# Attention and mixture of experts on one core: router products merged, score biases copied by ScalarE, and the order of five engines moved

## The chip, the core and the metric

One core of a Trainium2 chip runs the whole program. Its engines are TensorE (PE, matrix products into the PSUM banks), VectorE (DVE), ScalarE (ACT), GpSimd (POOL) and SyncE (SP, which here only issues DMA transfers). Each runs its own instructions strictly in order and waits for the others on semaphores. The metric is the device time of one execution in microseconds (us); lower is better.

## The reference

`x` is (16, 128, 128): 16 batches of 128 rows of 128 features. One layer of cross attention and one mixture of experts are added to it:

```python
scores = einsum('bhid,bhjd->bhij', Q, K) / sqrt(DH) + alibi_bias       # 16 heads of 8
x = x + (softmax(scores) @ V) @ Wo.T + bo                              # Q from layernorm(x), K and V from ctx
xf = layernorm(x)
shared = silu(xf @ Sg) * (xf @ Su) @ Sd
probs = softmax(xf @ Wr)                                               # 16 experts
cw = the two largest probs of a row, 0 elsewhere
routed = sum over experts e: (silu(xf @ Wg[e]) * (xf @ Wu[e]) @ Wd[e]) * cw[:, e]
x = x + routed + shared
```

The choice of the two experts must be the reference's. So the normalised rows and the weights Wr, Wg and Wu are each split into a rounded high part and a low part that holds the rest, and three of the four products of parts are summed (high by high, high by low, low by high).

## The kernel before

**Tiling.** The batches are taken in NG = 8 groups of two (NB = 2, T = 256 rows). A *step* works on four groups at a time: `step(f, a, p, q, abuf)` does the feed-forward part of group f, the attention of group a = f + 1, the projections of group p = f + 2 and the first layernorm of group q = f + 3. `run_steps` writes it seven times (f = 0; a loop of two steps that turns twice; f = 5, with no q; f = 6, with no p and no q). After that comes a tail with the feed-forward part of group 7 alone. In a step the routines of each engine stand in an order written out by hand; no scheduler moves anything.

**Feed-forward part of group f.** The 1024 features of the 16 experts are 8 *chunks* of 128, and the shared expert is the ninth (chunk 8). `up(f, c)` makes six products of 256 columns into a bank of `ps_up`, ACT takes `tanh` of it, DVE makes `gate` (L1082) and `hidden` (L1088) out of it. The chunk is then multiplied by the experts' weights, spread over the partitions in `crep`: this is `weigh_experts` on POOL (L1325), which works on pairs of chunks (pair 0 is chunks 0 and 1). Last, `down(f, chunks)` on PE (L554) adds the chunk's part of the output in `ps_m`. Most of `down(f, ...)` runs in the next step, as `late_down`.

**Where the experts' weights come from.** `x2n` (ACT, L776, one instruction per batch b) is transposed by `expert_in_T` (L487), copied by ACT to `x2_hi` (L783), and the rest goes to `x2_lo` (DVE, L1035). `router` (L494) makes the logits, six products of 16 columns. DVE then works through `router_max`, `router_shift` and `route(f, 0)` to `route(f, 6)`, whose last instruction writes `cw` (L1075). Between them stand the row maxima of the attention scores (`row_max`, L978) and the gates and hiddens. `weights_T` (PE, L502) transposes `cw`, `weights_copy` (ACT, L795) takes it out, and `spread_weights` (SP) writes it to DRAM (L252), waits, and reads it back in four DMAs of 256 KB (L258). The first two fill the half of `crep` that pairs 0 and 1 need (semaphore `s_crep[0]`), the other two the half for pairs 2 and 3 (`s_crep[1]`).

**Attention.** `scores(a, b, g)` makes four heads' scores (g = 0 to 3) of batch b in the bank `ps_s[g % 2]`. For g = 0 a product of 512 columns (L379) first puts the heads' distance biases there, and the scores of the heads are added to it. DVE takes the row maxima; they go through PE, ACT and a DMA into the operand of `scores_T`, whose exponentials ACT takes (L750). `project_out(a, 1)` (L481) ends the attention of a group; DVE adds it to the input (`residual1`, L1017) and takes the statistics of the second layernorm (L1022, L1029); POOL makes the inverse deviation of them (`inverse_deviation2(a, b)`, four small instructions, L1289 to L1297), and ACT makes `x2n` for the next step's feed-forward part.

**POOL's order in a step**: pairs 1, 2 and 3 of group f - 1, `add_bo`, `copy_ctx`, `inverse_deviation1(q)`, `inverse_deviation2(a, 0)`, pair 0 of group f, `inverse_deviation2(a, 1)`.

## Time and profile before

| | us |
|---|---|
| median of 3 runs (232.51 to 236.1) | 233.81 |
| the profiled execution, its own time | 234.2 |
| its span, first to last instruction | 232.4 |
| PE busy, x1938 | 214.3 |
| PE weight loads busy | 176.3 |
| DVE busy, x612 | 176.2 |
| ACT busy, x283 | 118.9 |
| POOL busy, x178 | 74.1 |

The page gives the busy time of each engine over the span. Its timeline lists instructions in order of start; in brackets is the idle time of the engine before one and what ended it. Products are pipelined, so PE's durations overlap: the time that one costs is the distance between two starts. PE's granted clock was 0.992 of full speed over the span.

### The profile page before, as it was taken

What the parts mean: (1) busy time and instruction counts of PE and PEld (TensorE: products, weight loads), DVE (VectorE), ACT (ScalarE), POOL (GpSimd) and SP (SyncE); (2) the same over time, 40 slices, a digit from 0 to 9 for tenths busy, and PEclk for the clock granted to TensorE, in tenths of its full rate; (3) what the DMA queues carried; (4) which work ended last, traced back from release to release, by engine and by line L of the source; (5) the groups of instructions that cost most, each with busy time, mean ns of one, the idle gap of its engine ahead of it and who ended that gap; (6) DMA issues with size and microseconds to landing.
All of it is one profiled execution on the core that took longest, in us unless ns stands there. A gap on an engine that the chain in (4) does not pass through costs nothing.

```text
span 232.4 us, 6077 instructions
## 1 busy us (share of the span) xinstructions
PE 214.3 (92%) x1938; PEld 176.3 (76%) x1938; DVE 176.2 (76%) x612; ACT 118.9 (51%) x283; POOL 74.1 (32%) x178
## 2 busy tenths in 40 slices
PE   2979876979999999999999999999999999989995
PEld 2767454866888878977897779878897789868884
DVE  4589646895799769986799579967985797664891
ACT  8467546276344754374436643663457335763310
POOL 2520025000680139111941086106800590046000
PEclk9999999799999999999999999999999999999999
DMA  4564288134303280327032621434124600350000
GB/s 158 155 112 151 80 125 295 59 93 119 68 19 88 59 200 3 104 52 188 16 103 49 150 53 56 89 95 116 37 72 97 158 0 4 95 116 0 1 25 23
DMA packets 13079, 20.24 MB, mean 87 GB/s; under 512 B 2800, under 2 KB 9440, under 8 KB 12544
## 3 DMA queue, kind: packets, MB, share of 16 engines
q1 hardware_dynamic: 12624, 18.77, 32.2%
q10 hardware_dynamic: 432, 1.19, 1.5%
q8 instruction: 12, 0.20, 0.4%
q14 instruction: 11, 0.09, 0.1%
HBM read 16.03 MB, written 3.78 MB: 85 GB/s over the span
## 4 chain that ended last, share of the span: by engine, by line
PE 53%; issue 14%; DVE 13%; DMA 9%; POOL 4%; ACT 3%; SPq 2%; DVEq 0%; ACTq 0%; POOLq 0%
PE ps_up L526 10%; PE ps_m L554 8%; PE ps_pv L459 5%; PE ps_up L531 4%; PE ps_st L440 4%; DVE nmax L978 4%; DMA stacks_sb<-qk_dram 4%; PE ps_s L382 3%; PE ps_pv L466 3%; POOL hid L1325 2%; DVE tg L1082 2%; PE ps_m L481 2%; DMA wd_sb<-in_wd 2%; PE ps_up L323 2%; DMA qk_dram<-qk_parts 2%
## 5 line engine op out<-in xcount | busy, mean ns | idle before, releaser
L978 DVE TENSOR_REDUCE nmax<-ps_s 128x4 f32<-128x512 f32 x64 | 42.7, 683 | 2.7 <-PE ps_s L382 2.1
L750 ACT ACTIVATE probs<-ps_st 128x512 f32<-128x512 f32 x64 | 36.8, 591 | 11.1 <-PE ps_st L440 10.7
L802 ACT ACTIVATE th<-ps_up 128x256 f32<-128x256 f32 x72 | 27.7, 384 | 26.9 <-PE ps_up L531 26.3
L554 PE MATMUL ps_m<-wd_sb,hid 128*128 128x128 f32 x288 | 40.3, 278 | 0.2 <-DVE hid L1224 0.2
L1082 DVE SCALAR_TENSOR_TENSOR tg<-th,ps_up 128x256 f32<-128x256 f32 x72 | 29.8, 414 | 13.2 <-ACT th L802 12.7
L1325 POOL TENSOR_TENSOR hid<-hid,crep 128x256 f32<-128x256 f32 x54 | 37.7, 728 | 0.2 <-issue 0.2
L554 PEld LDWEIGHTS ps_m<-wd_sb,hid 128*128 128x128 f32 x288 | 36.2, 191 | 1.1 <-DVE hid L1224 0.4
L1088 DVE TENSOR_TENSOR hid<-tg,ps_up 128x256 f32<-128x256 f32 x72 | 29.7, 413 | 1.0
L526 PE MATMUL ps_up<-x_hi,wg_hi 128*128 128x256 f32 x72 | 26.3, 365 | 1.4 <-ACT x_hi L783 1.0
L1289 POOL TENSOR_TENSOR ve<-mv,eps_sb 128x1 f32<-128x1 f32 x16 | 3.0, 189 | 70.5 <-DVE mv L1029 70.5
L440 PE MATMUL ps_st<-stacks_sb 98*128 98x128 f16 x256 | 24.9, 220 | 0.7 <-DMA stacks_sb<-nmT 0.5
L1281 POOL TENSOR_TENSOR ve<-mv,eps_sb 128x2 f32<-128x2 f32 x8 | 1.5, 194 | 65.7 <-DVE mv L939 65.7
L440 PEld LDWEIGHTS ps_st<-stacks_sb 98*128 98x128 f16 x256 | 17.4, 97 | 5.9 <-issue 1.8
L382 PE MATMUL ps_s<-stacks_sb 96*128 96x128 f16 x256 | 20.9, 222 | 0.2 <-DVE nmax L978 0.2
L531 PE MATMUL ps_up<-x_lo,wg_hi 128*128 128x256 f32 x72 | 20.6, 286 | 0.0
L526 PE MATMUL ps_up<-x_hi,wu_lo 128*128 128x256 f32 x72 | 20.5, 285 | 0.0
L531 PE MATMUL ps_up<-x_lo,wu_hi 128*128 128x256 f32 x72 | 20.4, 284 | 0.0
L526 PE MATMUL ps_up<-x_hi,wu_hi 128*128 128x256 f32 x72 | 20.4, 283 | 0.0
L526 PE MATMUL ps_up<-x_hi,wg_lo 128*128 128x256 f32 x72 | 20.3, 282 | 0.0
L382 PEld LDWEIGHTS ps_s<-stacks_sb 96*128 96x128 f16 x256 | 17.4, 99 | 3.6 <-DVE nmax L978 0.9
L459 PE MATMUL ps_pv<-probs,v_aug 128*32 128x384 f32 (+1 forms) x256 | 17.1, 385 | 0.5 <-ACT probs L750 0.5
L526 PEld LDWEIGHTS ps_up<-x_hi,wg_hi 128*128 128x128 f32 x72 | 13.8, 192 | 4.5 <-issue 1.6
(148 smaller groups left out, 436.4 us busy)
## 6 DMA issues: line engine op xcount, KB each, us to landing
crep<-cw_dram SPq DMA_DIRECT2D x28, 256.0 KB, 4.6
stacks_sb<-qk_dram SPq DMA_DIRECT2D x32, 128.0 KB, 3.3
qk_dram<-qk_parts SPq DMA_DIRECT2D x16, 128.0 KB, 1.8
out_y<-x_all SPq DMA_DIRECT2D x8, 128.0 KB, 4.5
wg_sb<-in_wgT ACTq DMA_DIRECT2D x1, 576.0 KB, 3.4
wu_sb<-in_wuT ACTq DMA_DIRECT2D x1, 576.0 KB, 5.0
wd_sb<-in_wd SPq DMA_DIRECT2D x1, 576.0 KB, 4.3
x_all<-in_x SPq DMA_DIRECT2D x2, 256.0 KB, 4.2
```

The lines of the kernel that those rows point to most:

```text
L382: last = mm(bank[:, o:o + P], qs[buf][0:ZROWS, h, b * P:(b + 1) * P], ks[buf][0:ZROWS, h, b * P:(b + 1) * P], start=(g > 0), stop=True, sk ...
L440: last = mm(bank[:, o:o + P], ks[buf][:, h, b * P:(b + 1) * P], qs[buf][:, h, b * P:(b + 1) * P], start=first, stop=True, skip_group_check ...
L459: last = mm(ps_pv[32 * c:32 * c + 32, r * 3 * P:(r * 3 + n) * P], v_aug[:, b, r, c, :], probs[:, b, h * P:(h + n) * P], start=True, stop=T ...
L526: mm(ps_up[c % 2][:, k, :], w[:, c, :], x2_hi[:], start=(k == 0 and n == 0), stop=False, skip_group_check=True)
L531: last = mm(ps_up[c % 2][:, k, :], hi[:, c, :], x2_lo[:], start=False, stop=True, skip_group_check=True)
L554: last = mm(ps_dn[:, b * P:(b + 1) * P], hid[:, buf, c, b * P:(b + 1) * P], wd_sb[:, c, :], start=(c == 0 and b == 0), stop=(c == SHARED), ...
L750: fn(probs[:, b, g * HG * P:(g + 1) * HG * P], scores_bank(a, g)[:], ACT.Exp).then_inc(exp_sb, 1)
L802: fn(th[:, c % 2, :], ps_up[c % 2][:, 0, :], ACT.Tanh, scale=0.5).then_inc(tanh_sb, 1)
L978: v.tensor_reduce(nmax[:, b, HG * g:HG * g + HG], ps_s[g % 2][:].rearrange("p (h j) -> p h j", h=HG), AX_X, ALU.max, negate=True).then_inc ...
L1082: v.scalar_tensor_tensor(out=tg[:, c % 2, :], in0=th[:, c % 2, :], scalar=1.0, in1=ps_up[c % 2][:, 0, :], op0=ALU.add, op1=ALU.mult).then_ ...
L1088: v.tensor_tensor(hid[:, buf, c, :], tg[:, c % 2, :], ps_up[c % 2][:, 1, :], ALU.mult).then_inc(hid_sb, 1)
L1325: g.tensor_tensor(hid[:, buf, c, :], hid[:, buf, c, :], crep[:, c, :], ALU.mult).then_inc(hc_sb, 1)
```

## The change

Five things are done. Line numbers in this section and in the diff are not the profile's.

1. The router's two weight parts stand side by side (`wr_parts`), so x2_hi meets both in one product of 32 columns and x2_lo meets the high part in one of 16: four products per step instead of six. DVE adds the two halves (`router_sum`) and the maximum and the shift read the sum.
2. For every a from 1 to 7 the bias product of `scores(a, b, 0)` is gone. ACT copies the biases into `ps_s[0]` (`seed_scores`, 128x512), for b = 0 in the step before, ahead of the last `attention_copy`; for b = 1 behind `x2_high`.
3. `project_out(f, 1)` moves from the end of a step to behind the first scores of the next one. Chunks 2 to 5 of `late_down` go forward: chunks 0 to 3 stand before `scores(a, 0, 2)`, chunks 4 and 5 between `expert_in_T` and `up(f, 0)`; 6 and 7 stay behind `up(f, 3)`.
4. POOL weighs pair 0 before `inverse_deviation2(a, 0)` and pair 1 before `inverse_deviation2(a, 1)`; pairs 2 and 3 stay in the next step. In the tail DVE weighs chunks 4 and 5 instead of 2 and 3, and POOL only pair 3.
5. ACT's `norm2(f, 0)` goes to the start of the next step, and both `qk_high` before `norm2(f, 1)`. On DVE `qk_low(p, 1)` goes before `x2_low`, `row_max(a, 1, 2)` behind `hidden(f, 2)`, and the first layernorm's instructions behind `route(f, 6)`.

```diff
-                else:
+                elif g > 0 or at_start(a):
                     pe.wait_ge(max_sb, n - 1)
-                if g == 0:
+                if g == 0 and not at_start(a):
+                    pe.wait_ge(seeds_sb, 2 * a - 1 + b)
+                elif g == 0:
                     mm(bank[:], dist16[:], slope_hi[:, 0:HG, :], start=True, stop=False, skip_group_check=True)
...
-                              start=(g > 0), stop=True, skip_group_check=True)
+                              start=(g > 0 and h == HG * g), stop=True, skip_group_check=True)
...
                 for b in range(NB):
-                    for n, (u, w) in enumerate(((x2_lo, wr_hi), (x2_hi, wr_lo), (x2_hi, wr_hi))):
-                        last = mm(ps_lg[:, b * E:(b + 1) * E], u[:, b * P:(b + 1) * P], w[:], start=(n == 0), stop=(n == 2))
+                    o = 2 * b * E
+                    mm(ps_lg[:, o:o + 2 * E], x2_hi[:, b * P:(b + 1) * P], wr_parts[:], start=True, stop=False, skip_group_check=True)
+                    last = mm(ps_lg[:, o:o + E], x2_lo[:, b * P:(b + 1) * P], wr_hi, start=False, stop=True, skip_group_check=True)
...
                 scores(a, 0, 0, abuf)
+                project_out(f, 1)
                 scores(a, 0, 1, abuf)
...
-                late_down(0)
-                late_down(1)
+                late_down(0, 1, 2, 3)
                 scores(a, 0, 2, abuf)
                 scores(a, 0, 3, abuf)
                 expert_in_T(f)
-                late_down(2)
+                late_down(4, 5)
...
+            def seed_scores(a, b):
+                act.wait_ge(max_sb, 2 * NHG * a + (NHG - 1 if b else -1))
+                if isinstance(a, int) and a == 1 and b == 0:
+                    act.wait_ge(bias_sb, 2)
+                fn(ps_s[0][:], bias_T[:, 0, :], ACT.Copy).then_inc(seeds_sb, 1)
...
             def step(f, a, p, q, abuf):
+                norm2(f, 0)
+                if p is not None: qk_high(p, 1)
+                if p is not None: qk_high(p, 0)
                 norm2(f, 1)
-                if p is not None: qk_high(p, 1)
                 x2_high(f)
-                if p is not None: qk_high(p, 0)
+                seed_scores(a, 1)
...
+            def router_sum(f):
+                dve.wait_ge(lg_mm, f + 1)
+                parts = ps_lg.rearrange("p (b n e) -> p b n e", b=NB, n=2)
+                v.tensor_reduce(lg[:], parts.rearrange("p b n e -> p b e n"), AX_X, ALU.add).then_inc(lg_sb, 1)
...
                 row_max(a, 0, 2)
+                if p is not None: qk_low(p, 1)
                 x2_low(f)
...
+                router_sum(f)
                 hidden(f, 1, 1 - abuf)
                 router_max(f)
-                row_max(a, 1, 2)
                 router_shift(f)
                 gate(f, 2)
                 hidden(f, 2, 1 - abuf)
+                row_max(a, 1, 2)
+                route(f, 0)
                 row_max(a, 1, 3)
...
                 if f is not None and not at_start(f):
-                    for pair in range(1, PAIRS):
+                    for pair in range(2, PAIRS):
                         weigh_experts(f - 1, pair, abuf)
...
                 if a is not None:
+                    if f is not None:
+                        weigh_experts(f, 0, 1 - abuf)
                     inverse_deviation2(a, 0)
                     if f is not None:
-                        weigh_experts(f, 0, 1 - abuf)
+                        weigh_experts(f, 1, 1 - abuf)
                     inverse_deviation2(a, 1)
```

POOL, in the step f = 5 between the copy of the context and the next step. `hid<-hid,crep x2` is one pair of chunks; ve, minus, rstd and nmr are `inverse_deviation2` of one batch. Before:

```order
L1318 COPY ctx_g<-ctx_all 128x256
L1289 TENSOR_TENSOR ve<-mv,eps_sb 128x1
L1290 TENSOR_TENSOR minus<-zero,mv 128x1
L1294 TENSOR_TENSOR rstd<-ve,neg_half 128x1
L1297 TENSOR_TENSOR nmr<-minus,rstd 128x1
L1325 TENSOR_TENSOR hid<-hid,crep 128x256 x2
L1289 TENSOR_TENSOR ve<-mv,eps_sb 128x1
L1290 TENSOR_TENSOR minus<-zero,mv 128x1
L1294 TENSOR_TENSOR rstd<-ve,neg_half 128x1
L1297 TENSOR_TENSOR nmr<-minus,rstd 128x1
L1325 TENSOR_TENSOR hid<-hid,crep 128x256 x6
```

and now:

```order
L1331 COPY ctx_g<-ctx_all 128x256
L1338 TENSOR_TENSOR hid<-hid,crep 128x256 x2
L1302 TENSOR_TENSOR ve<-mv,eps_sb 128x1
L1303 TENSOR_TENSOR minus<-zero,mv 128x1
L1307 TENSOR_TENSOR rstd<-ve,neg_half 128x1
L1310 TENSOR_TENSOR nmr<-minus,rstd 128x1
L1338 TENSOR_TENSOR hid<-hid,crep 128x256 x2
L1302 TENSOR_TENSOR ve<-mv,eps_sb 128x1
L1303 TENSOR_TENSOR minus<-zero,mv 128x1
L1307 TENSOR_TENSOR rstd<-ve,neg_half 128x1
L1310 TENSOR_TENSOR nmr<-minus,rstd 128x1
L1338 TENSOR_TENSOR hid<-hid,crep 128x256 x4
```

A pair now stands ahead of each of the two inverse deviations, and only two pairs follow.

PE, from the end of the step f = 5 into f = 6 (x2n is `expert_in_T`, wT,attnT is `project_out`, ps_m<-wd_sb,hid x2 is one chunk of `down`). Before:

```order
L329 MATMUL ps_st<-ident,xn 128x128 x2
L481 MATMUL ps_m<-wT,attnT 128x128
L205 REGISTER_ALU
L205 COMPARE_AND_BRANCH
L379 MATMUL ps_s<-slope_hi,dist 128x512
L382 MATMUL ps_s<-stacks_sb 128x128 x8
L338 MATMUL ps_st<-xnT,wT 128x256
L346 MATMUL ps_st<-ctx_all,wT 128x256
L554 MATMUL ps_m<-wd_sb,hid 128x128 x4
L382 MATMUL ps_s<-stacks_sb 128x128 x8
L487 MATMUL ps_st<-ident,x2n 128x128 x2
L554 MATMUL ps_m<-wd_sb,hid 128x128 x2
```

and now:

```order
L331 MATMUL ps_st<-ident,xn 128x128 x2
L207 REGISTER_ALU
L207 COMPARE_AND_BRANCH
L386 MATMUL ps_s<-stacks_sb 128x128 x4
L485 MATMUL ps_m<-wT,attnT 128x128
L386 MATMUL ps_s<-stacks_sb 128x128 x4
L340 MATMUL ps_st<-xnT,wT 128x256
L348 MATMUL ps_st<-ctx_all,wT 128x256
L559 MATMUL ps_m<-wd_sb,hid 128x128 x8
L386 MATMUL ps_s<-stacks_sb 128x128 x8
L491 MATMUL ps_st<-ident,x2n 128x128 x2
L559 MATMUL ps_m<-wd_sb,hid 128x128 x4
```

The bias product is gone, the output projection stands between two groups of scores, and four chunks instead of two are ahead of the transposes of x2n, two instead of one behind them.

## Rows read from the trace of the kernel before

**Rows 1.** The page: busy time of each engine.
```profile
PE 214.3 (92%) x1938; PEld 176.3 (76%) x1938; DVE 176.2 (76%) x612; ACT 118.9 (51%) x283; POOL 74.1 (32%) x178
```
**Rows 2.** Windows: length, then busy (count) PE, PEld, DVE, ACT, POOL, clock, DMA.
```profile
38.00:62.40 24.40, 21.32 (x188) 16.83 (x189) 17.79 (x71) 13.95 (x33) 4.61 (x14) 0.93 0.39 105
110.90:135.30 24.40, 23.92 (x230) 20.33 (x231) 19.99 (x74) 12.81 (x33) 9.69 (x23) 1.00 0.34 85
```
**Rows 3.** Timeline of PE (start, duration), bias product and router in one step.
```profile
116.44 0.39 PE L379 MATMUL ps_s<-slope_hi,dist 128*128 128x512 f16 x1
116.67 0.61 PE L382 MATMUL ps_s<-stacks_sb 96*128 96x128 f16 x8
...
117.37 0.28 PE L494 MATMUL ps_st<-wr_hi,x_lo 128*128 128x16 f32 x1
...
118.06 0.36 PE L526 MATMUL ps_up<-x_hi,wg_hi 128*128 128x256 f32 x1
```
**Rows 4.** Timeline of PE, end of that step.
```profile
134.42 0.38 PE L329 MATMUL ps_st<-ident,xn 128*128 128x128 f32 x2
134.95 0.49 PE L481 MATMUL ps_m<-wT,attnT 128*128 128x128 f32 x2
```
**Rows 5.** Timeline of DVE: the experts' weights of groups 0, 2, 3, 4, 6.
```profile
50.89 0.21 DVE L1075 TENSOR_TENSOR cw<-pr,rest 128x32 f32<-128x32 f32 x1
...
100.19 0.21 DVE L1075 TENSOR_TENSOR cw<-pr,rest 128x32 f32<-128x32 f32 x1
...
124.73 0.22 DVE L1075 TENSOR_TENSOR cw<-pr,rest 128x32 f32<-128x32 f32 x1
...
149.41 0.22 DVE L1075 TENSOR_TENSOR cw<-pr,rest 128x32 f32<-128x32 f32 x1
...
197.29 0.22 DVE L1075 TENSOR_TENSOR cw<-pr,rest 128x32 f32<-128x32 f32 x1
```
**Rows 6.** Tile crep: second of four reads, groups 2 and 4: issue; time to landing.
```profile
L258 SPq DMA_DIRECT2D crep<-cw_dram x1: 532/532/532, 105.2 to 105.2; - x1
...
DMA to landing us min/median/max: 4.2/4.2/4.2
...
L258 SPq DMA_DIRECT2D crep<-cw_dram x1: 536/536/536, 154.2 to 154.2; - x1
...
DMA to landing us min/median/max: 4.0/4.0/4.0
```
**Rows 7.** Timeline of POOL: pair 0 and the inverse deviations, two steps.
```profile
110.67 1.41 POOL L1325 TENSOR_TENSOR hid<-hid,crep 128x256 f32<-128x256 f32 x2
112.04 0.19 POOL L1289 TENSOR_TENSOR ve<-mv,eps_sb 128x1 f32<-128x1 f32 x1
...
134.06 0.19 POOL L1289 TENSOR_TENSOR ve<-mv,eps_sb 128x1 f32<-128x1 f32 x1 [7.54 <-DVE mv L1029]
...
135.22 1.41 POOL L1325 TENSOR_TENSOR hid<-hid,crep 128x256 f32<-128x256 f32 x2
```
**Rows 8.** Timeline of DVE from x_lo to the experts' weights, one step.
```profile
114.91 0.42 DVE L1035 TENSOR_TENSOR x_lo<-ps_st,x_hi 128x256 fp32r<-128x256 f32 x1
...
116.35 0.42 DVE L1082 SCALAR_TENSOR_TENSOR tg<-th,ps_up 128x256 f32<-128x256 f32 x1 [0.21 <-ACT th L802]
...
117.14 0.48 DVE L961 SCALAR_TENSOR_TENSOR qk_parts<-ps_st,bqk_sb,qk_parts 128x256 f16<-128x256 f32 x1
...
119.78 0.18 DVE L1041 TENSOR_REDUCE lmax<-ps_st 128x2 f32<-128x32 f32 x1
120.17 0.69 DVE L978 TENSOR_REDUCE nmax<-ps_s 128x4 f32<-128x512 f32 x1 [0.21 <-PE ps_s L382]
...
123.90 0.48 DVE L931 BATCH_NORM_STATS2 stats<-x_all 128x6 f32 x2
```
**Rows 9.** Timeline of ACT and PE, first step: x2n and its transposes.
```profile
38.99 0.48 ACT L776 ACTIVATE x2n<-x_all,nmr,rstd 128x128 f32<-128x128 f32 x1
...
39.53 0.44 PE L487 MATMUL ps_st<-ident,x2n 128*128 128x128 f32 x2 [1.06 <-ACT x2n L776]
```

More of the change, by code:

```diff
@@ L594, in first @@
                 project_x(2)
-                project_out(0, 1)
             def step(f, a, p, q, abuf):
@@ L681, in spread @@
                 last.then_inc(spread_mm, 1)
+            project_out(f, 1)
             keep_clock(6, ps_st[1][:, 0:P])
-            down(f - 1, (0, 1), 1 - last, f)
-            down(f - 1, (2, 3), 1 - last, by_dve=2)
+            down(f - 1, range(4), 1 - last, f)
+            down(f - 1, (4, 5), 1 - last, by_dve=2)
             expert_in_T(f)
@@ L691, in _ @@
             up(f, 2)
-            down(f - 1, (4,), 1 - last, by_dve=2)
             up(f, 3)
-            down(f - 1, (5,), 1 - last, by_dve=2)
+            down(f - 1, (6,), 1 - last, by_dve=2)
             up(f, 4)
-            down(f - 1, (6,), 1 - last, by_dve=2)
             weights_T_twice(f)
@@ L857, in second_half @@
                 values_copy(a, 1)
+                if p is not None: seed_scores(p, 0)
                 attention_copy(a, 1)
@@ L1227, in _ @@
             hidden(f - 1, 8, 1 - last)
-            weigh_late(2)
-            weigh_late(3)
+            weigh_late(4)
+            weigh_late(5)
             x2_low(f)
             gate(f, 0)
+            router_sum(f)
             router_max(f)
@@ L1362, in _ @@
             run_steps(pool, step)
-            for pair in range(2, PAIRS):
-                weigh_experts(NG - 2, pair, (NG - 2) % 2)
+            pool.wait_ge(s_crep[1], 32 * (NG - 2) + 32)
+            weigh_experts(NG - 2, PAIRS - 1, (NG - 2) % 2)
 def kernel(x, ctx_1024, L0_xattn_Wq, L0_xattn_bq, L0_xattn_Wk, L0_xattn_bk, L0_xattn_Wv, L0_xattn_bv, L0_xattn_Wo,
```

59 lines of the change are left out of this document (27 added, 32 removed).

## The prediction

> **What bounds the kernel now.** I read the page's busy times first. PE is busy for 214.3 of 232.4 us, DVE for 176.2, ACT for 118.9, POOL for 74.1 [rows 1]. Busy shares don't say who is waited for, so I read the windows step by step: in a middle step of 24.40 us PE is busy for 23.92 at full clock, in the first step for 21.32 of 24.40 with the granted clock at 0.93 [rows 2]. So PE bounds the middle steps, with little idle time, and less work on PE should help, unless a dependency becomes longer than PE's own work. A step repeats, so such a dependency has to be a loop from one step into the next. I looked for one through the things that move, in the timelines of DVE, POOL, SP and PE: the experts' weights.
>
> The loop of today is this. The weights `cw` of group 2 are done at 100.19 + 0.21 = 100.40, those of group 3 at 124.95, those of group 4 at 149.63 [rows 5]. From 100.40 the second read of `crep`, which completes the half that pairs 0 and 1 need, lands at 105.2 + 4.2 = 109.4, 9.0 us later; for group 4 it is 154.2 + 4.0 = 158.2, 8.6 us later [rows 6]. POOL starts pair 0 only at 110.67, because it makes the first inverse deviation before it [rows 7]. So the landing delays nothing today: it has about 1.3 us of slack. That slack is what step 4 of the change spends.
>
> **What the change gives PE.** The bias product costs 116.67 - 116.44 = 0.23 us [rows 3]; 14 of them go: 3.2 us. The six router products take 118.06 - 117.37 = 0.69, 0.115 each [rows 3]; two go, in 8 groups: 16 x 0.115 = 1.8 us. That 32 columns cost more than 16 I take as nothing: columns are few in both, and the products with 256 columns are started nearly as close together. The wait of `project_out` for its ScalarE copy (two transposes start at 134.42, the projection at 134.95, so at most 0.53 less their own work, about 0.3 [rows 4]) is filled with scores, 7 times: 2.0 us. In all 7.0 us, if PE stays the bound. The Trainium skill, "TensorE: Matmul & The Clock Gate", section "Wait — 56ns, not 53.3ns?", gives a floor of about 25 ns between starts for products this small; by it two router products would be worth 0.05 us a group and PE's gain 5.6 us. The row with 0.115 each decides.
>
> **What it adds.** ACT gets 14 copies of 128x512. They stand where ACT has room: it is busy for 12.81 of 24.40 us [rows 2]. The copy for b = 0 stands ahead of `attention_copy`, which waits for PE anyway; the one for b = 1 stands between `x2_high` and `tanh(f, 0)`, while PE makes `up(f, 0)`. I cost them at nothing; without that cover each would be a row-wide copy in front of a tanh. `router_sum` reads 64 numbers a partition. Between a reduction of 32 numbers (0.18) and one of 512 (0.69 [rows 8]) it is nearest the first; I take 0.17 of issue distance.
>
> **The moves, around one loop.** In the changed order POOL waits for the landing, then does pair 0, `inverse_deviation2(a, 0)`, pair 1 and `inverse_deviation2(a, 1)`, and only then ACT can make the second half of x2n. From rows of today:
> - `cw` to landing: 8.8, the mean of 9.0 and 8.6. The same transfers go out behind the same neighbours in SP's queue.
> - pair 0: 112.04 - 110.67 = 1.37. Inverse deviation: 135.22 - 134.06 = 1.16. Pair 1: 1.37 [rows 7].
> - second inverse deviation to `x_lo`: 114.91 - 112.04 = 2.87 [rows 7, 8], through ACT, the transposes and x2_hi.
>
> Sum 15.57, against 114.91 - 100.40 = 14.51 today: **1.06 us later**. The statistics come in time: mean and variance of batch 0 are ready at 134.06, those of batch 1 by 112.04 [rows 7], before POOL asks for them in the new order. PE does not hide this delay, though it has two more chunks of `down` ahead of the transposes.
>
> From `x_lo` to `cw` DVE is serial, 124.95 - 114.91 = 10.04 today [rows 5, 8]. Out go one `qk_low` (0.39 of its 0.48, the rest overlaps its neighbour), the statistics (0.40 of their 0.48), and two idle stretches of 0.21, for a tanh that a moved `qk_low` now covers and for scores that stand earlier on PE [rows 8]. In come the sum, 0.17, and about 0.3 for instructions that now stand directly behind the one they wait for (gate and hidden, maximum and shift, two route steps). 10.04 - 0.39 - 0.40 - 0.42 + 0.47 = 9.30: **0.74 us shorter**.
>
> The loop then takes 15.57 + 9.30 = 24.87. PE's own work would be a step of about 23.4, so the loop decides. Today the six laps from group 0 to group 6 take 197.51 - 51.10 = 146.41 [rows 5], 24.40 each. Changed: five laps of 24.87 and the last, without `qk_low`, of 24.48: 148.83, **+2.4**.
>
> **The ends.** In the first step ACT's second x2n starts at 38.99, and PE is idle for 1.06 before its transposes [rows 9]. It now has one x2n and two `qk_high` in front of it, about 0.4 each: x_lo of group 0 is 1.2 later; DVE's shorter path gives back 0.9: +0.3. The path into the tail repeats the POOL order: +0.2. In the tail PE has two router products (0.23) and two chunks of `down` less behind the transposes; the chunks are partly in gaps, and I take 0.5 for them: -0.7.
>
> Sum: 2.4 + 0.3 + 0.2 - 0.7 = +2.2 against the profiled execution of 234.2 (span 232.4 and 1.8 around it): 236.4. That execution was 0.4 above the median, so **236.0 us**.
>
> **The rivals.**
> - **A, the forecast**: the loop through crep and POOL closes at 24.87 a lap. Each 0.1 us in the landing (8.6 to 9.0 here) or in DVE's path moves the time by 0.6; with 0.4 either way on a lap, 233.5 to 239. Chance 0.55.
> - **B, PE stays the bound**: the landing comes over 1.3 us sooner after `cw` than today, or DVE's path is that much shorter. Then all of PE's 7.0 us count, less 1.2 in the first step and about 0.7 for waits that stay: 233.8 - 5.1 = 228.7. For it: PE has 23.92 of 24.40 busy, and the DMA queue is less crowded when `qk_low` comes earlier. Against it: the landing is 8.6 to 9.0 after `cw` in both rows, and nothing in that chain is removed. The Trainium skill, "DMA: Bandwidth & Descriptors", section on the fixed cost, fits a transfer as 2.0 us plus bytes over 436 GB/s. By that fit 256 KB would land after 2.6 us, the lap would be 23.3 and B would win. The trace disagrees: 4.2 and 4.0 [rows 6]. Chance 0.20.
> - **C, the clock**: PE now waits about 1 us at the transposes of every step. In the first step today an idle stretch of 1.06 there is followed by a granted clock of 0.93 over that window [rows 2, 9], which is 0.07 x 24.4 x 2 = 3.4 us at the lower level, 1.2 instead of 2.4 GHz, worth up to 1.7 us. If that happened in each of six steps it would be 10 us, in half of them 5, on top of A in part: 239 to 246, say 242. It decides from the point where the wait at the transposes reaches that of the first step. Against it: the other steps have no second wait right behind. The skill's page on the clock gate, section "HAM oscillation", says that a wait in each turn of a loop can bring the clock down in every turn; by it the upper figure holds. The trace shows one such wait only. Chance 0.12.
> - **D, gains and losses cancel**: DVE's path shortens by 0.3 more, laps come to 24.2 to 24.6, and the time is 231 to 234. Chance 0.13.
>
> **How the numbers follow.** The time is A's. A change of 2% is 4.7 us, about what a measurement of this kernel can tell from no change. Faster than 229.1: 0.12, more than half of B. Slower than 238.5: the upper end of A, 0.09, and C, 0.11: 0.20. Between: 0.68. The range leaves out some of B and of C: 229.3 to 240.0.
>
> **What would show it.** In the changed trace: PE's transposes of x2n wait for ACT, about 1 us a step, and ACT for POOL's nmr; POOL's pair 0 starts at the landing of crep's second read and the first inverse deviation right behind it; `cw` to `x_lo` is 15.6 and `x_lo` to `cw` 9.3; `cw` of groups 0 and 6 lie 148.8 apart. If POOL still waits for the statistics ahead of pair 0, or PE is idle for under 0.5 us a step, A is wrong and B or D holds. A granted clock below 0.97 in middle steps shows C.

## The result, and the profile after

The changed kernel takes **237.88 us** (median of 15 runs, 236.64 to 240.3), the kernel before 234.33 in runs on the same chip (232.51 to 236.15): ratio **1.0159, 95% interval 1.0135 to 1.0182**, slower by 3.7 us. The forecast was 236.0 with a range of 229.3 to 240.0. The profiled execution has a span of 236.5 where before had 232.4, so the traces hold 4.1 us to account for. The granted clock, taken over the whole execution, was 0.978 in the profiled one; three of the 15 had a value as low as that, four 0.986, eight 0.992 or 0.993 and none more.

Three numbers of each trace do this: when `cw` of group 0 is done (the start), how far `cw` of groups 0 and 6 lie apart (six laps), and what is left to the end.

| | start | six laps | rest | span |
|---|---|---|---|---|
| before | 51.10 | 146.41 | 34.89 | 232.4 |
| changed | 52.95 | 148.69 | 34.86 | 236.5 |
| difference | +1.85 | +2.28 | -0.03 | +4.1 |
| forecast | +0.3 | +2.4 | -0.5 | +2.2 |

The timeline of DVE has the rows (start, duration) that answer to [rows 5]; here are groups 0, 2, 3, 4 and 6.

```profile
52.73 0.22 DVE L1086 TENSOR_TENSOR cw<-pr,rest 128x32 f32<-128x32 f32 x1
...
102.67 0.21 DVE L1086 TENSOR_TENSOR cw<-pr,rest 128x32 f32<-128x32 f32 x1
127.56 0.22 DVE L1086 TENSOR_TENSOR cw<-pr,rest 128x32 f32<-128x32 f32 x1
152.89 0.21 DVE L1086 TENSOR_TENSOR cw<-pr,rest 128x32 f32<-128x32 f32 x1
...
201.43 0.21 DVE L1086 TENSOR_TENSOR cw<-pr,rest 128x32 f32<-128x32 f32 x1
```

The page's chain that ended last, by engine. Before, PE had 53% of it.

```profile
PE 29%; DMA 23%; DVE 19%; POOL 9%; issue 9%; ACT 7%; SPq 3%; DVEq 0%; ACTq 0%; POOLq 0%
```

**The loop.** POOL's timeline, then PE's and DVE's, in the step that answers to [rows 7] and [rows 8].

```profile
111.75 1.41 POOL L1338 TENSOR_TENSOR hid<-hid,crep 128x256 f32<-128x256 f32 x2 [5.99 <-DMA crep<-cw_dram]
113.12 0.19 POOL L1302 TENSOR_TENSOR ve<-mv,eps_sb 128x1 f32<-128x1 f32 x1
...
114.24 1.41 POOL L1338 TENSOR_TENSOR hid<-hid,crep 128x256 f32<-128x256 f32 x2
115.61 0.19 POOL L1302 TENSOR_TENSOR ve<-mv,eps_sb 128x1 f32<-128x1 f32 x1
```
```profile
117.38 0.44 PE L491 MATMUL ps_st<-ident,x2n 128*128 128x128 f32 x2 [0.39 <-ACT x2n L781]
```
```profile
118.45 0.42 DVE L1043 TENSOR_TENSOR x_lo<-ps_st,x_hi 128x256 fp32r<-128x256 f32 x1 [0.41 <-ACT x_hi L788]
```

Read it downwards from `cw` at 102.88. Pair 0 waits for the landing, 8.87 later, and takes 1.37; then come the inverse deviation (1.12), pair 1 (1.37), the second inverse deviation, and x_lo 2.84 after its start. The whole is 118.45 - 102.88 = **15.57**, and x_lo to `cw` is 127.78 - 118.45 = **9.33** for 9.30. That the first is the forecast's number to the hundredth is luck of this lap: the six laps have 14.78 to 15.89 there, on average 1.0 more than before (1.06 was forecast), and 9.27 to 9.66 from x_lo to `cw`, on average 0.63 less (0.74 was forecast). POOL never waited for the landing before; now the page's waits have this row (total, times, longest):

```profile
POOL hid L1338 <- DMA crep<-cw_dram: 29.8, 5, 6.3
```

**The first step** is where the forecast went wrong. ACT and PE, to be held against [rows 9]; then windows (length, busy PE, PEld, DVE, ACT, POOL, clock, DMA share).

```profile
37.89 1.16 ACT L829 ACTIVATE wd_sb<-wd_sb 128x1152 f32<-128x1152 f32 x1 [1.68 <-DMA wd_sb<-in_wd]
38.96 0.48 ACT L781 ACTIVATE x2n<-x_all,nmr,rstd 128x128 f32<-128x128 f32 x1
39.34 0.82 ACT L737 ACTIVATE qk_parts<-ps_st,bqk_sb 128x256 f16<-128x256 f32 x2
40.05 0.48 ACT L781 ACTIVATE x2n<-x_all,nmr,rstd 128x128 f32<-128x128 f32 x1
```
```profile
40.59 0.69 PE L491 MATMUL ps_st<-ident,x2n 128*128 128x128 f32 x2 [1.79 <-ACT x2n L781]
```
```profile
38.00:62.40 24.40, 21.47 (x173) 17.41 (x170) 17.48 (x65) 13.86 (x32) 3.19 (x9) 0.79 0.40 106
```
```profile
38.00:41.00 3.00, 1.00 (x10) 0.54 (x7) 1.43 (x3) 2.54 (x5) 1.59 (x6) 0.90 0.70 231
41.00:50.00 9.00, 8.53 (x46) 7.75 (x45) 6.26 (x17) 2.93 (x8) 0.00 (x0) 0.50 0.27 66
50.00:62.00 12.00, 11.53 (x118) 8.89 (x117) 9.40 (x44) 8.39 (x19) 1.20 (x3) 0.97 0.41 102
```

PE idles 1.79 where it idled 1.06 before. Then the granted clock is 0.50, the level of 1.2 GHz, from 41 to 50. In the profiled execution of the kernel before that level ends by 44:

```profile
41.00:44.00 3.00, 3.00 (x18) 2.63 (x17) 1.96 (x7) 0.77 (x2) 0.00 (x0) 0.50 0.00 0
44.00:50.00 6.00, 5.30 (x49) 4.39 (x48) 5.90 (x22) 3.04 (x8) 0.00 (x0) 0.97 0.37 100
```

### The profile page after: what moved, and what is told of

Its sections match the earlier page's. It is cut to its first block, busy times and chain, and to the rows that moved or that the text cites. A ratio compares the mean times of both kernels' runs of the same rounds, so it can differ in the third digit from the quotient of the medians.

```text
span 236.5 us, 6044 instructions
## 1 busy us (share of the span) xinstructions
PE 213.6 (90%) x1908; PEld 175.7 (74%) x1908; DVE 177.2 (75%) x620; ACT 127.2 (54%) x297; POOL 73.9 (31%) x178
## 4 chain that ended last, share of the span: by engine, by line
PE 29%; DMA 23%; DVE 19%; POOL 9%; issue 9%; ACT 7%; SPq 3%; DVEq 0%; ACTq 0%; POOLq 0%
DMA crep<-cw_dram 9%; DVE nmax L986 7%; PE ps_up L531 7%; POOL hid L1338 6%; DMA cw_dram<-cwT 5%; PE ps_m L559 5%; DMA stacks_sb<-qk_dram 4%; DVE tg L1093 4%; PE ps_up L536 3%; ACT x2n L781 2%; DVE hid L1099 2%; PE ps_up L325 2%; DMA wd_sb<-in_wd 2%; PE ps_pv L463 2%; PE ps_st L491 2%
## 5 line engine op out<-in xcount | busy, mean ns | idle before, releaser
L531 PE MATMUL ps_up<-x_hi,wg_hi 128*128 128x256 f32 x72 | 26.9, 373 | 1.9 <-DVE hid L1099 1.0
L386 PE MATMUL ps_s<-stacks_sb 96*128 96x128 f16 x256 | 23.5, 226 | 1.5 <-DVE nmax L986 1.3
L531 PEld LDWEIGHTS ps_up<-x_hi,wg_hi 128*128 128x128 f32 x72 | 14.2, 197 | 5.1 <-DVE hid L1099 3.0
L781 ACT ACTIVATE x2n<-x_all,nmr,rstd 128x128 f32<-128x128 f32 (+1 forms) x16 | 7.9, 492 | 14.3 <-POOL nmr L1310 14.3
```

The costliest lines, as they stand in the source:

```text
L386: last = mm(bank[:, o:o + P], qs[buf][0:ZROWS, h, b * P:(b + 1) * P], ks[buf][0:ZROWS, h, b * P:(b + 1) * P], start=(g > 0 and h == HG * g ...
L531: mm(ps_up[c % 2][:, k, :], w[:, c, :], x2_hi[:], start=(k == 0 and n == 0), stop=False, skip_group_check=True)
```

## The experiments

Ratios are to the kernel before, run on the same chip (interval in brackets). "Start", "laps" and "rest" are the columns of the table above, from the run's own profiled execution. Laps of one execution scatter by a few tenths to 1.5, in one trace by more, so medians and ratios carry the verdicts. "At full clock" is said of executions whose granted clock was 0.998 or more over the whole execution; it is on record for every execution of these runs.

### First group: undo the two suspects

**Experiment 1: POOL and down as before**, inside the changed kernel. The chunks of `down` that follow, and those of the tail, go back with them.

```diff
-                        weigh_experts(f, 0, 1 - abuf)
                     inverse_deviation2(a, 0)
-                        weigh_experts(f, 1, 1 - abuf)
+                        weigh_experts(f, 0, 1 - abuf)
                     inverse_deviation2(a, 1)
...
-                late_down(0, 1, 2, 3)
+                late_down(0)
+                late_down(1)
```

> The changed kernel with one part undone: POOL again makes the first inverse deviation, pair 0, the second inverse deviation and only in the next step pairs 1 to 3, and PE's chunks of down (with DVE's two late chunks in the tail) stand where they stood before. The router, the bias copies and DVE's order stay changed. Theory of the loop: from cw to x_lo is again 14.5 (the changed kernel has 15.57), x_lo to cw stays 9.3, a lap is 23.8, six laps 143 instead of 148.7, and the first step stays 1.85 late: 237.9 - 5.7 = 232.2, ratio to the kernel before 0.985 to 0.995. Rival, that the extra time of the laps comes from somewhere else (the bias copies on ACT or the sum on DVE): six laps stay at 148 and the time at 237 to 238. Second rival, that PE's own work then bounds: a lap of 23.4 and 230.

Measured: 235.62, ratio 1.0074 (1.0043 to 1.0105); start 53.18, laps 146.69, rest 35.2. The laps lose 2.0 of the 2.3, so what they gained came from the order of POOL or the chunks placed to suit it; experiments 10 and 13 tell the two apart. But the laps stop at 24.45, about the old 24.40, not at 23.8, and the time at 235.6, not at 232.2: `cw` to x_lo is 14.21 to 15.06, and x_lo to `cw` 9.34 to 10.16 where the expectation had 9.3. POOL's row shows what is last now: the statistics of the attention output, not the landing.

```profile
111.56 0.19 POOL L1308 TENSOR_TENSOR ve<-mv,eps_sb 128x1 f32<-128x1 f32 x1 [6.24 <-DVE mv L1043]
```
```profile
113.30 0.29 DVE L1031 TENSOR_TENSOR x_all<-ps_m,xb 128x128 f32 x1 [1.21 <-PE ps_m L485]
...
114.51 1.29 DVE L992 TENSOR_REDUCE nmax<-ps_s 128x4 f32<-128x512 f32 x2 [0.37 <-issue]
```

From the residual of batch 1 at 113.30 DVE works almost without a gap to `cw` at 127.06. That stretch hangs on PE's `project_out`, and DVE's list in it did not get shorter by what PE saved. (This is read from the trace; no run isolates it.)

**Experiment 2: ScalarE's first step as before.**

```diff
                 x_T(2)
+                norm2(0, 0)
                 act.wait_ge(s_wd, 16)
...
+                if at_start(f): norm2(f, 1)
                 if p is not None: qk_high(p, 1)
                 if p is not None: qk_high(p, 0)
-                norm2(f, 1)
+                if not at_start(f): norm2(f, 1)
```

> The changed kernel with ScalarE's order of the first step put back: the first half of x2n ahead of the copy of wd, the second directly behind it, and the two halves of q and k after them. All other steps as in the changed kernel. Theory (the start was late because PE was idle for 1.79 us in front of its transposes and the granted clock then stayed at 0.50 for ten microseconds): the idle stretch is again about 1.1 us, the granted clock is back at full by 44 to 45 us, cw of group 0 is done 1.5 to 1.8 us earlier, near 51.3, and the time is 1.5 to 1.8 lower: 236.2, ratio 1.008. Rival, that the start was late by the order on DVE (the moved gate and scores) and the clock is chance: cw of group 0 only 1.1 earlier or less, the clock still at 0.50 past 46 us, ratio 1.011 or more.

Measured: 236.00, ratio 1.0074 (1.0035 to 1.0112), start 51.20. The start is back by 1.75 and the median by 1.9. The clock part of the expectation missed: it was 0.53 from 41 to 44 and still 0.67 from 44 to 50. The profiled execution, 238.56, lies well above the median, so its laps (150.79) are not used. The twelve executions show what the clock is worth in one and the same kernel: four at full clock took 234.40 to 234.59, five at 0.993 took 235.82 to 236.80.

**Experiment 3: put eight idle transposes into the idle stretch, and nothing else.**

```diff
+                if at_start(f): keep_clock(8)
                 expert_in_T(f)
```

> The changed kernel with eight transposes of the identity on PE in front of the transposes of x2n, in the first step alone: they do nothing but fill the idle stretch of 1.79 us. x_lo of group 0 comes as late as in the changed kernel (41.7). Theory of the clock: the granted clock stays at full in the first step, PE's work of about 10 us there runs at 2.4 instead of 1.2 GHz, cw of group 0 is 1.0 to 1.8 us earlier and the ratio to the kernel before is 1.008 to 1.012. Rival, that DVE's and ScalarE's order sets the first step and the slow PE is hidden behind them: cw of group 0 stays at 52.7 to 53.0 although the clock is at full, ratio 1.016.

Measured: 235.78, ratio 1.0080 (1.0046 to 1.0113). x_lo is as late as in the changed kernel, 41.75 for 41.73, and yet the start is 50.74: x_lo to `cw` takes 8.99 instead of 11.22. The stretch is filled only in part: PE still idles 1.08 behind the transposes. The laps of this execution (237.69, above the median) are 150.38, the same loop with other scatter.

```profile
38.00:50.00 12.00, 9.03 (x81) 7.36 (x80) 9.61 (x32) 7.19 (x17) 1.70 (x6) 1.00 0.36 111
```

The low clock cost 2.2 in the trace and 1.9 by the ratios (0.0079 of 234). This is the step of the forecast that failed, shown. The late x2n was not free either: in the traces of experiments 13 and 16, which have the kernel before's order in the first step and full clock there, the start is 49.77 and 49.59, about 1.0 earlier than here.

Sorted by the granted clock of each execution, the medians are (number of executions in brackets; those of the kernel before are from the four groups that ran beside the experiments):

| granted clock | kernel before | changed kernel | experiment 3 |
|---|---|---|---|
| 0.998 to 1.00 | 233.19 (53) | none | 235.64 (10) |
| 0.991 to 0.993 | 234.88 (43) | 237.45 (8) | none |
| 0.985 to 0.986 | none | 237.94 (4) | 236.68 (2) |
| 0.978 to 0.979 | 236.52 (8) | 239.21 (3) | none |

Read across, the change costs 2.6 and 2.7 where both kernels have the clock, and 2.5 at full clock, with experiment 3 standing in for the changed kernel. (The runs of a row are from different chips, whose medians for the kernel before at full clock lie within 233.17 to 233.43.) Read down, the kernel before is 1.7 slower at 0.99 than at full clock and 3.3 slower at 0.978. The changed kernel never ran at full clock in 15 executions, the kernel before did in half of its own. That accounts for about the last 1 us of the loss.

**Experiment 4: both undone, and the copy of wd out of the way** (it goes behind the first bias copy of step 0). Experiment 1's edit is in it too; here is the rest.

```diff
                 x_T(2)
-                act.wait_ge(s_wd, 16)
-                fn(wd_sb[:], wd_sb[:], ACT.Copy, scale=0.5).then_inc(wd_half, 1)
+                norm2(0, 0)
...
                 seed_scores(a, 1)
+                if at_start(f):
+                    act.wait_ge(s_wd, 16)
+                    fn(wd_sb[:], wd_sb[:], ACT.Copy, scale=0.5).then_inc(wd_half, 1)
```

> Both undone together, and the copy of wd on ScalarE moved behind the first bias copy of the first step, so that neither half of x2n waits for the transfer of wd. If the two terms add: six laps of 23.8 to 23.9 (the first theory), the first step at 51 or earlier, since both halves of x2n are ready before 38.9 where the changed kernel has the second at 40.5: 237.9 - 5.7 - 2.5 = 229.7, range 228 to 231.5, ratio 0.98. If the laps turn to PE's own work: 228. If the moved copy of wd delays the first tanh (1.2 us on ScalarE) and with it the steps: 231 to 232.

Measured: 232.87, ratio 0.9965 (0.9931 to 1.0000); start 48.81, laps 146.72, rest 35.2. That is above the range I gave: the start came out better than expected, the laps again not below 24.45. What PE saves is idle time now: it is busy for 23.05 of 24.00 here, for 23.62 in the same window of the kernel before.

```profile
98.00:122.00 24.00, 23.05 (x217) 19.27 (x218) 19.95 (x70) 13.52 (x33) 9.86 (x22) 1.00 0.35 87
```

### Second group: each part alone, on the kernel before

**Experiment 5: POOL's order with the moved chunks** (the reverse of experiment 1's edit).

> The kernel before with one part of the change alone: POOL's order (pair 0, first inverse deviation, pair 1, second inverse deviation), with the chunks of down on PE and DVE's late chunks in the tail placed to suit it. Theory of the loop: cw to x_lo is 15.5 as in the changed kernel and x_lo to cw stays at the 10.0 to 10.2 of the kernel before; a lap is 25.6, six laps 153.5 instead of 146.4, and the time 234.3 + 7 = 241, ratio 1.025 to 1.035. The first step keeps its start, so nothing else is lost. Rival, that the loop through crep explains only the difference between the changed kernel and the first experiment (2.0 us in all): laps of 24.7 to 24.8 and a ratio of 1.008 to 1.012.

Measured: 240.33, ratio 1.0224 (1.0158 to 1.0291): 5.2 slower. The sum of the loop said 7; the rival said 2 to 3. Its profiled execution was disturbed (244.0), but in four of its laps `cw` to x_lo is a plain 15.14 to 15.61 where before has 14.1 to 14.7. The loop holds, with three quarters of its forecast price, and by this part alone the change loses more than it loses in all. With six executions, 238.62 to 244.01, the size is rough.

**Experiment 6: the bias copies.** PE's side is shown in part; ACT's copies come with it as in the change.

```diff
-                if g == 0:
+                if g == 0 and not at_start(a):
+                    pe.wait_ge(seeds_sb, 2 * a - 1 + b)
+                elif g == 0:
                     mm(bank[:], dist16[:], slope_hi[:, 0:HG, :], start=True, stop=False, skip_group_check=True)
```

> The kernel before with the bias copies alone: ScalarE copies the first heads' biases into the score bank, and PE leaves out 14 products of 0.23. If PE's work bounds the steps: six laps 2.8 shorter, 143.6, ratio 0.987. If the laps are set by a chain that runs through DVE as well (the first experiment had six laps of 146.7 though PE had 0.7 to 1.0 less to do in each): 146.0 to 146.4, ratio 0.997 to 1.002. If the copy in front of the first tanh delays it: laps over 24.5, ratio 1.003 or more.

Measured: 235.04, ratio 1.0022 (0.998 to 1.0063). PE makes 14 products of 0.23 less, ACT 14 copies more, and the time does not follow.

**Experiment 7: the router's merged product and DVE's sum.**

```diff
+                    mm(ps_lg[:, o:o + 2 * E], x2_hi[:, b * P:(b + 1) * P], wr_parts[:], start=True, stop=False, skip_group_check=True)
+                    last = mm(ps_lg[:, o:o + E], x2_lo[:, b * P:(b + 1) * P], wr_hi, start=False, stop=True, skip_group_check=True)
...
+                router_sum(f)
                 router_max(f)
```

> The kernel before with the router's merged product and DVE's sum of the halves alone. PE has two products of 0.115 less in each group, DVE has one more reduction, 0.13 to 0.2, between the router and cw. If PE bounds: six laps 1.4 shorter, ratio 0.994. If DVE's path from x_lo to cw is on the chain: x_lo to cw is 10.2 to 10.4 instead of 10.0 to 10.2 and six laps are 0 to 1.2 longer, ratio 1.000 to 1.005; this is what I expect.

Measured: 236.84, ratio 1.0103 (1.0051 to 1.0156); x_lo to `cw` 10.47, 10.79, 10.00 and 10.56 in groups 1 to 4 where before has 10.25, 10.21, 10.04 and 10.20; rest 35.2 for 34.9. Twice the loss I expected. The trace has x_lo to `cw` of group 0 at 11.29 under a lower clock, but that is not why the median is late: four of the six executions ran at full clock and took 236.23 to 236.85, where the kernel before at full clock took 232.84 to 233.74 beside them. Those 3.2 us are more than the sum's own 0.13 to 0.2 in eight groups; where the rest goes is open.

**Experiment 8: the second output projection moved.**

```diff
                 scores(a, 0, 0, abuf)
+                project_out(f, 1)
                 scores(a, 0, 1, abuf)
...
                 if q is not None: project_x(q)
-                project_out(a, 1)
```

> The kernel before with the second output projection moved behind the first scores of the next step, and nothing else. If PE bounds, its wait of about 0.3 a step is gone: six laps 1.8 shorter, ratio 0.992. If the laps go through DVE, which needs the projection for the residual and the statistics of batch 1: the residual comes no earlier, or up to 0.3 later, and six laps are 0 to 1.8 longer, ratio 1.000 to 1.008.

Measured: 234.88, ratio 1.0028 (0.9991 to 1.0064), laps 147.36. No gain from PE's shorter wait; six of the twelve executions ran at full clock and took 233.42 to 235.15.

So the three parts that take work or waiting from PE, 7.0 by the forecast's count, gain nothing one by one. Each of them also adds or moves something elsewhere (ACT's copies, DVE's sum, the projection that DVE's residual needs), so these runs don't price PE's work alone; experiment 11 does. The fifth part, the new order on ACT and DVE in the middle steps, was never run by itself.

### Third group: what sets the laps

**Experiment 9: the kernel before with the copy of wd moved**, here behind the second `qk_high` of the first step.

> The kernel before with one thing moved on ScalarE: the copy of wd, which waits for its transfer until 37.9, stands behind the second qk_high of the first step, so that neither half of x2n waits for it. In the fourth experiment the same move gave an x_lo of group 0 at 39.71, the granted clock at full from 38 on, and cw of group 0 at 48.81, against 40.42 and 51.10 in the kernel before. If the first step's clock is worth what those rows say: cw of group 0 at 48.8 to 49.2, laps unchanged at 146.4, time 2.0 to 2.3 lower, ratio 0.990 to 0.992, so the fourth experiment's gain is all from this and none from the change under study. If the laps of the fourth experiment are shorter for the change's own sake: ratio here 0.999 or more.

Measured: 232.97, ratio 0.9941 (0.9915 to 0.9968); start 49.31, laps 146.32. Experiment 4's gain was that of its start: 0.9965 there, 0.9941 here, intervals that overlap. And the start's gain is the clock's: eleven of the twelve executions ran at full clock, with a median of 232.94, and the kernel before at full clock took 233.19.

**Experiment 10: crep read in pairs**, in the changed kernel.

```diff
-                for part in range(2):
+                for c0, n0, done in ((0, 2, s_cpair), (2, 2, s_crep[0]), (4, 4, s_crep[1])):
...
-                if pair in (0, PAIRS // 2):
-                    pool.wait_ge(s_crep[2 * pair // PAIRS], 32 * f + 32)
+                if pair == 0: pool.wait_ge(s_cpair, 32 * f + 32)
+                if pair == 1: pool.wait_ge(s_crep[0], 32 * f + 32)
+                if pair == PAIRS // 2: pool.wait_ge(s_crep[1], 32 * f + 32)
```

> The changed kernel with the first half of crep read as two pairs of 128 KB reads in place of one pair of 256 KB, pair 0's chunks first, and POOL's pair 0 waiting for its own 128 KB reads alone. Nothing leaves the kernel, two more reads are issued a step. Theory of the loop: pair 0 starts 0.5 to 0.9 earlier after cw than the 8.87 of the changed kernel, cw to x_lo falls from 15.4 to 15.9 to 14.7 to 15.0, and with the first step as it is (cw of group 0 at 52.9) the time falls by 3 to 4 to the 234 to 235.6 of the first experiment, ratio 1.003 to 1.009. Rival, that reads are bound by what all of them move and not by size: pair 0 starts no earlier, or later for the two more issues, ratio 1.014 to 1.025.

Measured: 232.51, ratio 0.9927 (0.9888 to 0.9966): 5.4 below the changed kernel, more than I expected, though nothing is computed less. Laps are 144.25, or 24.04 each. Pair 0 starts 108.25 - 100.51 = 7.74 after `cw` (8.87 in the changed kernel):

```profile
100.30 0.21 DVE L1087 TENSOR_TENSOR cw<-pr,rest 128x32 f32<-128x32 f32 x1
```
```profile
108.25 1.42 POOL L1340 TENSOR_TENSOR hid<-hid,crep 128x256 f32<-128x256 f32 x2 [4.86 <-DMA crep<-cw_dram]
```

**Experiments 11 and 12: less PE, less DVE**, both from experiment 4's kernel. The first leaves out one of the six products of `up`, so its output is less exact; the second takes each row maximum over the first 32 columns of a head only.

```diff
                     for n, w in enumerate(weights):
+                        if (k, n) == (1, 1): continue
```

> The fourth experiment's kernel with one of six products in each up left out (x_hi by the low part of the up weights; the output is less exact): 0.12 less on PE in 9 chunks, 1.05 a step, nothing less on any other engine. If the chain that sets the laps of 24.45 runs mostly through PE: laps shorter by 0.8 to 1.05, six laps 140.5 to 142, ratio to the kernel before 0.965 to 0.975. If it runs mostly through DVE: six laps 144.5 to 146.5, ratio 0.985 to 0.996.

Measured: 230.33, ratio 0.9817 (0.9759 to 0.9874), start 50.62, laps 145.43, rest 34.3.

```diff
-                v.tensor_reduce(nmax[...], ps_s[g % 2][:].rearrange("p (h j) -> p h j", h=HG), AX_X, ALU.max,
+                v.tensor_reduce(nmax[...], ps_s[g % 2][:].rearrange("p (h j) -> p h j", h=HG)[:, :, 0:32], AX_X, ALU.max,
```

> The fourth experiment's kernel with every row maximum on DVE taken over the first 32 of 128 columns of each head (the softmax is shifted by another number): each of 8 in a step falls from 0.68 to about 0.25, and DVE has 3.4 less a step, PE as before. If DVE's serial stretch from the residual of batch 1 through x_lo to cw is on the chain: x_lo to cw shorter by 1 or more, laps 23.5 or less, six laps under 141, ratio under 0.975. If PE's own order sets the laps: six laps 145 to 146.7, ratio 0.99 to 0.997.

Measured: 229.25, ratio 0.9785 (0.9712 to 0.9858), start 48.48, laps 142.49, rest 36.5; x_lo to `cw` is 7.9 to 8.1 for 9.35 to 10.15, but from the second lap on `cw` to x_lo takes 15.6 to 16.3 for 14.2 to 15.1.

Against experiment 4's 0.9965, taking about 1.05 a step from PE alone is worth 0.0148 of the time, 3.5 us, and taking about 3.2 a step from DVE (64 maxima, 25 us in all) is worth 0.0180, 4.2 us. Their intervals overlap, with five and four executions, so the two can't be told apart; both are clear of experiment 4. The laps of single traces say less: experiment 11's six are 1.3 shorter with one odd first lap of 25.07, without which the other five are 2.1 shorter, 0.4 each. So neither engine sets the laps by itself. Of each microsecond taken from PE about 0.4 comes back (3.5 of 8.4), of each taken from these maxima on DVE about 0.2 (4.2 of 25). The two halves of a lap show the handover: what DVE saves behind x_lo returns in part as a longer way from `cw` to x_lo. Both ratios lie between the values that the two theories gave, experiment 12's just above the 0.975 of DVE's.

### Fourth group: control, sum, and the router once more

**Experiment 13: crep in pairs, in the kernel before** (experiment 10's edit).

> The kernel before with the reads of crep in pairs, as in the sixth to eighth group of runs on the changed kernel, and nothing else. In the kernel before, POOL starts pair 0 behind the first inverse deviation and 1.3 us after the landing. Theory of the loop: an earlier landing changes nothing: six laps 146 to 146.8, ratio 0.998 to 1.002. Rival, that smaller reads help the other transfers too (the shift rows wait in the same queue): laps of 24.1, ratio 0.992 or less; two more issues in that queue could also cost up to 0.5 %.

Measured: 233.06, ratio 0.9967 (0.9937 to 0.9996). The same edit is worth 0.8 where the landing has slack and 5.4 where the loop runs through it. The edit changes no engine's order and no chunk in either kernel, so this is the plainest proof of the loop. Laps of 147.31 show no gain (one of them has 25.63); the start was 49.77 with the clock at full in the first step, though that step's code is the old one: in this kernel the clock there differs between executions.

**Experiment 14: pairs, and experiment 4's start, in the changed kernel.**

> The changed kernel with both shares of the loss taken away: the reads of crep in pairs, and ScalarE's first step with both halves of x2n ahead of q and k and the copy of wd behind the first bias copy. If they add: six laps 144.2 as with the pairs alone, cw of group 0 at 48.8 to 49.3 instead of 51.6, so 232.5 - 2.5 = 230.0, ratio 0.980 to 0.984. If the earlier start is eaten by the laps, as its own profile shows for the second experiment: 231.5 to 232.5, ratio 0.988 or more.

Measured: 230.39, ratio 0.9845 (0.9801 to 0.9890); start 49.82, laps 144.23, rest 34.85. The two shares add, just above the 0.980 to 0.984 that I expected; the start kept some low clock (0.86 from 38 to 50).

**Experiment 15: the same with the router as before.**

> The kernel of the run above with the router as in the kernel before: six products in a group and no sum on DVE. If the sum lies on DVE's path and that path is on the chain: x_lo to cw 0.13 to 0.2 shorter, six laps 0.8 to 1.2 shorter and the tail 0.2 to 0.3, ratio 0.004 to 0.006 below that run. If PE's 0.23 a group is worth as much: the same ratio within 0.002. If PE decides: 0.004 above it.

Measured: **228.13, ratio 0.9761 (0.9720 to 0.9803)**, 5.5 below the kernel before and the best of all. Start 48.67, laps 142.85, rest 34.6; x_lo to `cw` is 8.98 to 9.33 after the first step where experiment 14 has 9.11 to 9.67. Without the sum DVE has 0.13 to 0.2 less on its stretch, and that is worth more than PE's two products. The ratio falls by 0.0084 where 0.004 to 0.006 was expected; part of that is the clock, for five of its six executions ran at full clock and three of experiment 14's. Full clock against full clock it is 228.06 for 229.75, 1.7 less, and the traces have 1.38 in the laps and 0.27 in the rest.

```profile
48.46 0.21 DVE L1084 TENSOR_TENSOR cw<-pr,rest 128x32 f32<-128x32 f32 x1
...
191.30 0.22 DVE L1084 TENSOR_TENSOR cw<-pr,rest 128x32 f32<-128x32 f32 x1
```

**Experiment 16: the kernel before with its first idle stretch filled** (four transposes).

> The kernel before with four transposes of the identity on PE in front of the transposes of x2n in the first step, filling its idle 1.06 us. x_lo of group 0 stays at 40.4. If the low clock from 40.9 to 44.3 in the kernel before costs time: x_lo to cw of group 0 falls from 10.68 to 9.0 to 10.0, the ratio is 0.993 to 0.997. If it is hidden: ratio 0.999 to 1.001.

Measured: 234.50, ratio 1.0014 (0.998 to 1.0047). In the profiled execution, at full clock, x_lo to `cw` of group 0 is 9.72 instead of 10.68, but the median doesn't move. The executions say why: the fill did not keep the clock. Six of the twelve ran at full clock (median 233.70) and six at 0.991 to 0.993 (235.04), about as the kernel before does (15 of the 23 beside it at full clock, median 233.28). So this run can't show that the low clock is hidden; by these medians it costs the kernel before more than 1 us whenever it comes.

## Why the prediction was right or wrong

- **Which way, and by what: right.** Rival A was the case. The loop closes through the landing, pair 0, an inverse deviation and pair 1: 15.57 and 9.33 for 15.57 and 9.30 in the lap shown. Six laps grew by 2.28 for 2.4; the traces of experiments 2 and 3, with the same loop, have 150.79 and 150.38, so that close a match is partly luck. The forecast's sign of being wrong, PE idle for under 0.5 a step, did not come by PE's whole idle time, which is 24.80 - 24.03 = 0.77 in the window below. But the waits for x2n that it had in mind are 0.33 to 0.52, half of the 1 us that it named.

```profile
113.60:138.40 24.80, 24.03 (x231) 20.08 (x228) 20.27 (x75) 14.20 (x34) 9.36 (x21) 1.00 0.31 83
```

- **The step that failed is "The ends", first step, +0.3; it measured +1.85.** Its first half was right: x_lo of group 0 is 1.3 later (1.2 forecast). Its second half counted on getting 0.9 back through DVE's shorter list. Experiment 3 shows that list at full clock: x_lo to `cw` is 8.99 for the kernel before's 9.7 to 10.0. But PE was at 1.2 GHz until 50, and the interval became 11.22. The term put the clock at nothing. Over all executions (the table behind experiment 3) the change costs 2.5 to 2.7 at equal clock, not far from the forecast's +2.2. The rest of the 3.7 is that the changed kernel paid for the low clock in every execution and the kernel before in half of them. I had the row, 1.06 idle with a clock of 0.93 [rows 2, 9], and used it only in rival C for all middle steps. There the clock stays at 1.00. I never asked what 1.2 more would do in the one step where the row stood.
- **Rival C did not happen in the middle steps**: none of any trace here has a clock under 0.9 on its page. "HAM oscillation", the section of the Trainium skill's "TensorE: Matmul & The Clock Gate" that I weighed for it, describes a loop whose clock falls in every turn, but behind DMA waits of several microseconds. Waits of 0.33 to 0.52, or the 1 us that I forecast, are not that case, and the section gave no ground for the upper figure.
- **The tail, -0.5, measured -0.03.** The parts alone say why: the rest is 34.6 with POOL's order and chunks alone and 35.2 with the router alone, for 34.9 before. The chunks gave 0.3 of their 0.5. The router, put down as a gain of 0.23 for PE, was a loss of 0.3 through DVE's sum.
- **Rival B's condition and its price did not belong together.** In experiment 10 pair 0 starts at its landing, 7.74 after `cw` in the lap shown, 0.9 to 1.3 sooner than the landings of [rows 6]. That is near B's condition, and the time falls to 232.5, not to 228.7: "all of PE's 7.0 us count" was wrong. PE was 98% busy in the middle steps [rows 2], and still the parts that relieve it gained nothing in experiments 6 to 8, and a saving on PE alone came back at 0.4 in experiment 11. High occupancy was no proof that PE bounds; it shares the chain with DVE.
- **What can be told apart.** The forecast called 2%, 4.7 us, about the least that a measurement of this kernel can tell from no change. The result's interval is 0.24% either way, 0.55 us.
- **The transfer.** The trace's 4.2 and 4.0 decided against the fit of 2.0 us plus bytes over 436 GB/s in the Trainium skill's "DMA: Bandwidth & Descriptors", section "Anatomy of one DMA — SWDGE (gpsimd) path". The fit is for transfers that GpSimd issues; SyncE issues these. By it halving a read is an estimated 0.3. POOL's start moved by 8.87 - 7.74 = 1.1.
- **PE's price of a product** held: four router products lie 0.115 apart, with 32 columns too.

## What to carry to other kernels

When a change spends slack, name every loop that shares the resource and test the edit that restores the slack: here splitting one transfer turned a loss of 1.6% into a gain. Time saved on a 98% busy engine comes back only in part, here about 0.4 of it, while another engine's serial stretch follows; time added to that stretch can cost its full length in every lap. And where a trace already shows the clock falling at one place, a change there must be priced over many executions, by how often and how long the clock falls in them, and not from one trace.

## What the runs showed of the hardware

**The low clock can outlast an idle stretch by far, and the stretch's length does not foretell it.** In the changed kernel 1.79 us of idle in front of PE's transposes was followed by 9 us at 0.50, though PE was busy for 8.53 of them. But experiment 10, with the same first step and 1.69 of idle, has 0.92 from 44 to 50, and experiment 13, with 1.05, has no low clock, where the kernel before with 1.06 has 3 us of it. Experiment 11 idles there only for 0.37, 0.20 and 0.56, in three pieces, and still has 0.50. From 44 to 50, in the order 10, 13, 11:

```profile
44.00:50.00 6.00, 5.02 (x47) 4.23 (x46) 5.42 (x19) 2.54 (x7) 0.00 (x0) 0.92 0.25 67
```
```profile
44.00:50.00 6.00, 4.43 (x41) 3.29 (x40) 5.86 (x29) 3.81 (x9) 0.00 (x0) 1.00 0.37 100
```
```profile
44.00:50.00 6.00, 6.00 (x34) 5.16 (x35) 5.04 (x23) 2.17 (x7) 0.00 (x0) 0.50 0.20 45
```

What does differ from kernel to kernel is how often it comes. Of the executions of the changed kernel and of experiments 1 and 10, which keep ScalarE's order of its first step, 1 in 39 ran at full clock; of the kernel before 53 in 104; of experiment 3, with eight transposes more, 10 in 12; of experiment 9, with the copy of wd moved, 11 in 12. What decides it in a single execution, no run here shows.

**Two reads of 128 KB serve a waiting engine sooner than two of 256 KB, by 1.1 us in the laps compared.** Time to landing of the reads of crep issued from 101 to 205 in experiment 10, where four of six a step are 128 KB, and of the 256 KB reads from 100 to 170 in the changed kernel:

```profile
DMA to landing us min/median/max: 2.8/3.4/4.9
```
```profile
DMA to landing us min/median/max: 3.6/4.6/5.5
```

**Why executions of one kernel differ by 3 us** is first of all the low clock, which every trace here that has it shows in the first step: the kernel before took 232.27 to 235.19 in 53 executions at full clock, 233.75 to 235.87 in 43 at 0.991 to 0.993 and 235.73 to 237.11 in eight at 0.978. A second source can be the transfer of the attention shifts (`nmT`). In experiment 16, whose middle steps are those of the kernel before, one lap takes 25.98 where the others take 23.90 to 24.69, and PE waits 1.3 for `nmT` in it. In experiment 6's profile PE waits for it three times between 51 and 215, in the kernel before twice in the whole span, 0.5 in all:

```profile
PE ps_st L442 <- DMA stacks_sb<-nmT: 3.3, 3, 1.3
```
